# Gate and up products opened ahead of the turned signs, with the first tanh, a row's square and two forward scans moved

**Profile.** One profiled execution on the slowest core, in us unless ns is written; L12 is line 12 of the kernel. 1 busy time (PEld: TensorE's weight loads), 2 busy tenths in 40 slices (PEclk: granted clock), 3 DMA queues, 4 the chain that ended last, 5 costly groups with the idle time before them and its releaser, 6 DMA issues.

```text
span 577.6 us, 6137 instructions
## 1 busy us (share of the span) xinstructions
PE 404.5 (70%) x1878; PEld 185.7 (32%) x1878; DVE 497.4 (86%) x712; ACT 327.7 (57%) x628; POOL 360.9 (62%) x299
## 2 busy tenths in 40 slices
PE   0001139687739969979498999794979989997810
PEld 0000014233314434424143444342434433444500
DVE  2989758899999968999999689999987799586797
ACT  3752724555546887545578774447787635457405
POOL 2384695877776765766587467557685755535246
PEclk9999999889869979989889799897999999998555
DMA  7500011000024020001000110000000100130004
GB/s 246 220 18 9 11 54 38 18 18 19 19 78 177 19 74 18 30 8 39 18 18 19 73 39 18 19 18 30 27 1 1 37 0 0 58 131 0 0 1 111
DMA packets 14512, 25.04 MB, mean 43 GB/s; under 512 B 3152, under 2 KB 3344, under 8 KB 14480
## 3 DMA queue, kind: packets, MB, share of 16 engines
q1 hardware_dynamic: 13040, 24.62, 12.1%
q0 software_dynamic: 1440, 0.04, 0.7%
HBM read 20.42 MB, written 4.24 MB: 43 GB/s over the span
## 4 chain that ended last, share of the span: by engine, by line
DVE 40%; PE 20%; issue 18%; ACT 9%; POOL 7%; POOLq 0%; DVEq 0%; ACTq 0%
DVE F L1102 9%; DVE G L1109 6%; PE ps L891 3%; PE ps L893 3%; DVE F L1118 3%; PE ps L892 3%; DVE G L1134 3%; DVE ps L1126 2%; PE ps L1000 2%; PE ps L1001 2%; PE ps L1002 2%; DVE Tg L1343 2%; DVE Tg L1347 2%; DVE xs L1292 2%; ACT Tg L825 2%
## 5 line engine op out<-in xcount | busy, mean ns | idle before, releaser
L891 PE MATMUL ps<-base_hi,wg_hi 128*128 128x512 f16 x352 | 141.0, 401 | 59.1 <-POOL base_lo L444 28.1
L892 PE MATMUL ps<-base_lo,wg_hi 128*128 128x512 f16 x352 | 140.6, 400 | 0.0
L893 PE MATMUL ps<-base_hi,wg_lo 128*128 128x512 f16 x352 | 140.1, 398 | 0.0
L561 POOL TENSOR_TENSOR h_lo<-Tg,h_hi 128x512 f16<-128x512 f32 x44 | 51.8, 1177 | 89.4 <-ACT h_hi L843 89.3
L1000 PE MATMUL ps<-wd_hi,h_hi 128*128 128x512 f16 x176 | 69.5, 395 | 24.5 <-POOL h_lo L561 15.4
L843 ACT ACTIVATE h_hi<-Tg 128x512 f16<-128x512 f32 x44 | 27.7, 628 | 97.4 <-DVE Tg L1347 97.4
L1109 DVE TENSOR_TENSOR_SCAN G<-ps,F 128x512 f32<-128x512 f32 x64 | 78.9, 1275 | 1.1
L891 PEld LDWEIGHTS ps<-base_hi,wg_hi 128*128 128x128 f16 x352 | 35.8, 102 | 110.1 <-POOL base_lo L444 30.8
L1001 PE MATMUL ps<-wd_lo,h_hi 128*128 128x512 bf16 x176 | 69.5, 395 | 0.0
L1002 PE MATMUL ps<-wd_hi,h_lo 128*128 128x512 f16 x176 | 69.1, 393 | 0.0
L428 POOL TENSOR_TENSOR ekv<-E,vs 128x512 f32<-128x512 f32 x32 | 41.3, 1290 | 38.3 <-ACT vs L616 18.3
(11 more groups left out here) (169 smaller groups left out, 883.2 us busy)
## 6 DMA issues: line engine op xcount, KB each, us to landing
kbuf<-in_kT SPq DMA_DIRECT2D x32, 256.0 KB, 3.0
xTb<-in_xT SPq DMA_DIRECT2D x4, 1024.0 KB, 5.1
z<-in_x SPq DMA_DIRECT2D x4, 1024.0 KB, 9.8
out<-z SPq DMA_DIRECT2D x16, 256.0 KB, 2.6
h_lo<-in_gu_pack SPq DMA_DIRECT2D x1, 704.0 KB, 6.5
xf<-in_gu_scale SPq DMA_DIRECT2D x1, 704.0 KB, 7.8
z<-in_dn_pack SPq DMA_DIRECT2D x1, 640.0 KB, 11.4
h_hi<-in_dn_scale SPq DMA_DIRECT2D x1, 640.0 KB, 11.9
```

What stands on the lines that cost most here:

```text
L561: g.tensor_tensor(h_lo[:, j, :], Tg[:, j % 2, :], h_hi[:, j, :], ALU.subtract).then_inc(s["hidden_low"], 1)
L891: nc.tensor.matmul(dst, wg_hi[:, m, cols], base_hi[:, m, :], start=(m == 0), stop=False)
L892: nc.tensor.matmul(dst, wg_hi[:, m, cols], base_lo[:, m, :], start=False, stop=False)
L893: return nc.tensor.matmul(dst, wg_lo[:, m, cols], base_hi[:, m, :], start=False, stop=(m == CT - 1))
```

**Old kernel.**

| what | value |
|---|---|
| time, median of 3 | 578.45 us (578.03 to 579.86) |
| the profiled execution, its time and its span | 580.01 us, 577.6 us |
| VectorE (DVE) busy | 497.4 us, 86% |
| TensorE (PE) busy | 404.5 us, 70% |
| GpSimd (POOL) busy | 360.9 us, 62% |
| ScalarE (ACT) busy | 327.7 us, 57% |
| forward scan of E (L1102), mean of 32 | 1215 ns |
| forward scan of ekv (L1102), mean of 32 | 1198 ns |
| mean granted TensorE clock | 0.902 |

**Reference program.**

```python
def _bi_wkv(r, k, v, w, u, time_emb):
    ...
    def step(carry, x):
        a, b = carry
        ekv_t, ek_t = x
        a = a * decay + ekv_t
        b = b * decay + ek_t
        return ((a, b), (a, b))
    ...
    num = nf + nb - ekv + euk * vf
    den = df + db - ek + euk
    base = jax.nn.sigmoid(r.astype(jnp.float32)) * (num / jnp.maximum(den, 1e-08))
...
    gate_up = jnp.einsum('bsh,oh->bso', x, w_gu)
    gate, up = (gate_up[..., :I], gate_up[..., I:])
    h = jax.nn.silu(gate) * up
    y = jnp.einsum('bsi,hi->bsh', h, w_down)
    rms = jnp.sqrt(jnp.mean(y * y, axis=-1, keepdims=True) + EPS)
    return y / rms
...
    x = x + _L0_ffn_ref(_L0_cond_ref(x, side, side, w0, u0, cond), gate_up, down)
    x = x + _L1_ffn_ref(_L1_cond_ref(x, side, side, w1, u1, cond), ...)
```

```python
    xn = (x - mu) * jax.lax.rsqrt(var + LN_EPS) * ln_gamma + ln_beta
    input_sigs = jnp.sign(xf)
    cluster_scores = input_sigs @ cluster_sigs.T
    tile_scores = input_sigs @ tile_sigs.T
```

**Modification.** On TensorE, in batches 1 to 3, three of the four gate products of pair 0 now come first, then the transposed signs, then three of the up products, then the last gate and the last up. On ScalarE the tanh of a batch's first gate goes from behind the copied signs to right behind the tanh of the last row's x1; the square of the fourth row's y goes to the start of the third row; deviations and the normalising of the third row change place. GpSimd takes the fourth row's root first in the third row. On VectorE the two forward scans of the next batch's first step go from the first pair into the fourth row, in front of the mixed row, and the beta addition of that row goes behind the mixed row; the backward scans stay.

```diff
--- before.py
+++ after.py
@@ -511,6 +511,8 @@
             def rows(t, first=True, second=True, cap=None, weigh=None):
 
                 c, c1 = t % TC, (t - 1) % TC
+                if first and c == TC - 2 and t < NCH - TC:
+                    y_root(t + 1)
                 if second:
                     g.wait_ge(s["variance_ready"], t)
                     g.tensor_tensor(stat[:, RSTD, c1:c1 + 1], stat[:, VAREPS, c1:c1 + 1], half[:, :], ALU.pow).then_inc(s["variance_root"], 1)
@@ -518,8 +520,6 @@
                     y_root(t)
                 if first and c >= 2 and t < NCH - TC:
                     residual(t)
-                    if c + 1 < TC:
-                        y_root(t + 1)
                 if second and t < NCH:
                     g.wait_ge(s["normalised"], t)
                     g.tensor_tensor(xf[:, c1, :], xf[:, c1, :], gam[:, :], ALU.mult).then_inc(s["gamma_applied"], 1)
@@ -714,6 +714,16 @@
                 a.wait_ge(s["y_squares_summed"], t + 1)
                 a.activation(stat[:, SSQEPS, c:c + 1], stat[:, SSQ, c:c + 1], ACT.Copy, scale=1.0 / C, bias=1e-6 / 64.0).then_inc(s["y_mean_square"], 1)
 
+            def gate_tanh(b, j):
+
+                e = PAIRS * b + j
+                a.wait_ge(s["gate_ready"], e + 1)
+                if j >= 2:
+                    a.wait_ge(s["hidden_low"], e - 1)
+                elif b > 0:
+                    a.wait_ge(s["hidden_low"], PAIRS * b)
+                a.activation(Tg[:, j % 2, :], ffn_bank(j, 0), ACT.Tanh, scale=2.0).then_inc(s["silu_tanh_ready"], 1)
+
             def rows(t, first=True, second=True, third=True, mixes=(None, None, None, None)):
 
                 b, c, c1 = t // TC, t % TC, (t - 1) % TC
@@ -739,7 +749,7 @@
                     if second:
                         normalise()
                 elif c == TC - 2:
-                    deviations(t - 1)
+                    y_squares(t + 1)
                 if first:
                     if mixes[3] is not None:
                         exponentials(shares[mixes[3]])
@@ -754,9 +764,9 @@
                         squares(mixes[2])
                     if not final and c == TC - 2:
                         signs(t - 2)
-                        normalise()
-                        y_squares(t + 1)
+                        deviations(t - 1)
                     elif not final and c == TC - 1:
+                        gate_tanh(b + 1, 0)
                         deviations(t - 1)
                         signs(t - 2)
                         normalise()
@@ -766,6 +776,7 @@
                         y_squares(t + 1)
                     if not final and c == TC - 2:
                         split_base(b + 1, splits(b, PAIRS + c))
+                        normalise()
                 if first and c + 1 < TC:
                     q1_row(t + 1)
 
@@ -814,21 +825,12 @@
                 if weigh is not None and steps[weigh][2] == 0:
                     tanh_x(*steps[weigh][:2])
 
-            def gate_tanh(b, j):
-
-                e = PAIRS * b + j
-                a.wait_ge(s["gate_ready"], e + 1)
-                if j >= 2:
-                    a.wait_ge(s["hidden_low"], e - 1)
-                elif b > 0:
-                    a.wait_ge(s["hidden_low"], PAIRS * b)
-                a.activation(Tg[:, j % 2, :], ffn_bank(j, 0), ACT.Tanh, scale=2.0).then_inc(s["silu_tanh_ready"], 1)
-
             for b in range(B):
                 mix(b, -1)
                 if b > 0:
                     copy_signs(TC * (b - 1))
-                gate_tanh(b, 0)
+                else:
+                    gate_tanh(b, 0)
                 for j in range(PAIRS):
                     e = PAIRS * b + j
                     if b > 0 and j < TC - 1:
@@ -956,13 +958,16 @@
 
                         pe.wait_ge(s["hidden_ready"], e)
                         pe.wait_ge(s["quotient_rows"], TC * b - 1)
+                        for m in range(CT - 1):
+                            pe.wait_ge(s["input_low"], CT * b + m + 1)
+                            product(0, 0, m)
+                        turn_signs(TC * (b - 1))
                         pe.wait_ge(s["mixed_ready"], TC * b - 1)
-                        for m in range(CT):
-                            pe.wait_ge(s["input_low"], CT * b + m + 1)
-                            for part in range(2):
-                                last = product(0, part, m)
-                                if m == CT - 1:
-                                    last.then_inc(s[("gate_ready", "up_ready")[part]], 1)
+                        for m in range(CT - 1):
+                            product(0, 1, m)
+                        pe.wait_ge(s["input_low"], CT * (b + 1))
+                        product(0, 0, CT - 1).then_inc(s["gate_ready"], 1)
+                        product(0, 1, CT - 1).then_inc(s["up_ready"], 1)
                     else:
                         for part in range(2):
                             if j >= 2:
@@ -1006,7 +1011,8 @@
                             turn_quotient(t + i)
                     if c == (1 if b == B - 1 else TC - 1):
                         turn_quotient(TC * b + TC - 1)
-                turn_signs(TC * b)
+                if b == B - 1:
+                    turn_signs(TC * b)
 
             for t in range(NCH - TC, NCH):
                 score(t)
@@ -1088,6 +1094,10 @@
                 nc.vector.tensor_scalar(E[:, :], kbuf[:, n % 2, :], 30.0, None, ALU.min).then_inc(s["side_capped"], 1)
 
             def scans(k):
+                forward(k)
+                backward(k)
+
+            def forward(k):
 
 
                 b, m, l = steps[k]
@@ -1101,6 +1111,11 @@
                         v.wait_ge(s["exp_value_ready"], shares[k] + 1)
                     nc.vector.tensor_tensor_scan(F[:, i, dst, :], d.broadcast_to([P, T]), src[:, :], 0.0,
                                                  ALU.mult, ALU.add).then_inc(s["forward_scanned"], 1)
+            def backward(k):
+
+                b, m, l = steps[k]
+                i = k % 2
+                d = decay_ps[:, (l * CT + m) * B + b:(l * CT + m) * B + b + 1]
                 v.wait_ge(s["forward_scanned"], 2 * k + 2)
                 nc.vector.tensor_scalar(edge_ps.unsqueeze(2), F[:, i, :, T - 1:T], turn[:, l, m, b:b + 1], None,
                                         ALU.mult).then_inc(s["edge_set"], 1)
@@ -1247,11 +1262,14 @@
                     nc.vector.tensor_tensor(xf[:, c2, :], xf[:, c2, :], bet[:, :], ALU.add).then_inc(s["beta_applied"], 1)
 
                 early = first and c >= 2 and t < NCH - TC
+                ahead = early and c == TC - 1
                 if early:
                     x1()
                 if start:
                     start()
-                if third:
+                if ahead:
+                    forward(mixing(t // TC + 1, 0)[0])
+                elif third:
                     shift()
                 add_own(w)
                 if first and not early:
@@ -1267,9 +1285,13 @@
                     nc.vector.scalar_tensor_tensor(xf[:, c, :], y_bank(t), 1.0, xf[:, c, :], ALU.add, ALU.mult,
                                                    accum_out=stat[:, SUM, c:c + 1]).then_inc(s["mixed_ready"], 1)
                     first_factor(r)
+                    if ahead:
+                        shift()
                 second_factor(r)
                 gate_input(r)
-                if scan is not None:
+                if scan is not None and not first and t % TC == 0:
+                    backward(scan)
+                elif scan is not None:
                     scans(scan)
 
             def split_base(b, ms):
```

**Effect.** The kernel now needs 1.7% more time.

The changed kernel takes 588.58 us (588.34 to 588.91) beside 578.97 us for the kernel before in the same comparison. The ratio is 1.0167, 95% interval 1.0147 to 1.0186: slower by 9.6 us. The profiled execution took 588.34 us, with a span of 586.3 us. In these views the SiLU product is L1365, the hidden product L1369, the tanh of a gate L725, the own weight L1133, the beta addition L1262, the copy of the signs L798, and gate and up products are L893 to L895.

A forecast was written before the change was run, and what follows sets the result against it. ScalarE's chain from the second gate's tanh to the own weight was taken to set the end. Three hand-overs gave +3 us at full clock or +10 us at half, mixed about +4.5 us: 583.0 us, range 573.5 to 589.0 us.

The forecast's parts named there:

- The wait for the first tanh goes: VectorE, each hand-over: the 2.89 us wait goes, SiLU product 1.6 us sooner, but this does not set the end.
- The end hangs on the second gate's tanh: Hand-over: own weight at 223.57 us follows ScalarE's chain, running back 5.3 us to that tanh at 217.99 us.
- The beta addition behind the scans: VectorE, hand-over: beta addition near 213.2 us, 1.9 us later, holds the signs, so pair 1 starts 1.1 us later.
- The clock: TensorE, after idling about 4.7 us: pair 1's twelve gate products may take 5.1 us instead of 2.6 us.
- two cases: Each hand-over's sum: +0.9 us at full clock or +3.4 us at half; thrice, +3 or +10 us; mixed, about +4.5 us.
- the case of +10 us: TensorE at half clock behind the gap: +3.4 us per hand-over, +10 us over three.
- The moved scans as the root of the late start: Hand-over: signs wait for the beta addition put behind scans and mixed row, 1.9 us later; pair 1 1.1 us later.
- The other way round: Second tanh holds nothing up; VectorE keeps 1.6 us plus part of a 1.18 us wait: 571 us; faster given 0.30.

**Why the prediction had the way right and the size wrong.**

A hand-over is where one batch's rows meet the next batch's pairs, and there are three. Pair 0 and pair 1 are a batch's first two gate and up products. The score is TensorE's product with the signs of the batch's first row, the second tanh is that of pair 1's gate, and the own weight is VectorE's product with the own exponential, for which ScalarE's chain behind that tanh is needed.

The main cause of the 9.6 us: the change moves TensorE's idle gap from in front of pair 0 to a place behind it, in front of the first row's score, and pair 1's gate, on whose tanh ScalarE's chain to the own weight hangs, then runs its first products at half rate. The gap before that score is 4.24 us at each of the three hand-overs, the granted clock behind it is 0.50 (1.2 GHz), and the way from the score to the second tanh grows from 3.37 to 5.06, 6.01 and 4.68 us, 5.6 us together; a later start of the score adds 2.2 us. With 18 products added in that gap, the way is 3.38 us again and the kernel takes 583.29 us instead of 588.58 us. With pair 1's gate taken ahead of the score it takes 576.07 us, less than the 578.85 us of the kernel before beside it.

- **The wait for the first tanh goes, and it does not set the end.** Right. The 2.89 us of VectorE's idle time are gone, the first SiLU product starts 1.12 us sooner, or 1.76 us after taking off the 0.64 us by which this trace already ran behind (forecast 1.6 us), and the own weight still starts later, at 226.66 us instead of 223.57 us.
- **The end hangs on the second gate's tanh, through ScalarE's chain to the own exponential.** Right. The own weight starts 5.51 to 5.59 us after the second tanh in both kernels, whatever the tanh's own time.
- **The beta addition behind the scans delays the copied signs, and the score and pair 1 with them, by 1.1 us.** The mechanism is right. With VectorE's part alone on the kernel before (the two forward scans ahead of the mixed row, the beta addition behind it), ScalarE waits 2.83 us for that addition, the score comes 1.84 us later and the kernel takes 591.04 us. In the full change the later score is worth 0.82, 0.18 and 1.19 us, less than 1.1 us at two of the three hand-overs and 2.2 us together.
- **The clock.** This is the step that failed. I named two cases, +3 us at full clock and +10 us at half, and gave a number between them, about +4.5 us, which neither case makes: in it the clock counts for less than 2 us, and it measured 5.6 us. The trace of the kernel before already showed gaps of 4.64, 3.83 and 3.46 us, each with the half rate behind it, and the new gap was reckoned at 4.7 us; it measured 4.24 us, and the half rate came at all three hand-overs. What those rows spoke for was the case of +10 us. The term's size was off too: I took all twelve gate products at half rate, 2.5 us each time, where 1.69, 2.64 and 1.30 us were lost, because the clock came back after about seven, eleven and four to five products.
- **The moved scans as the root of the late start.** Only half the story, and I had told it as the whole. With VectorE's part of the change put back, and the rest kept, the kernel still takes 587.65 us: there the score starts only 0.2 us later at the first hand-over, but TensorE, having opened pair 0 before the signs, is done some 3 us sooner and stands idle for 3.62 us, and the clock falls. So the new orders on TensorE, ScalarE and GpSimd are together enough to make the costly gap. Whether TensorE's is enough alone is not shown: in that kernel ScalarE's new order has the copied signs 1.1 us later than before.
- **The other way round**, that VectorE keeps its gain at 571 us, did not happen. Part of such a gain is there once pair 1's gate is freed from the copied signs: that kernel takes 2.8 us less than the kernel before, with VectorE's new order kept.

The Trainium skill, "TensorE: Matmul & The Clock Gate", section "Wait — 56ns, not 53.3ns?", states 426.7 ns from one 512-column product to the next while the array is cold and 215.7 ns once it is warm. The trace agrees: the starts behind the gap are 0.43 us apart, and 0.22 us once the clock is back.

What stays open: the hand-overs account for 7.6 us of the 9.6 us. The changed kernel's trace brings 0.64 us from the first batch, where the programs do the same, and such a lag differs between traces without an order that I could see (0.3 to 1.8 us in the experiments). The spans of the two profiled executions differ by 8.7 us; the one of the kernel before took 580.01 us, 1.0 us more than its median. TensorE's new order, ScalarE's, and the early square and root of the fourth row were not tried alone; VectorE's wait of 1.18 us for that root is gone from the trace.

**What to carry to other kernels.**

Work pulled ahead on an engine that runs its program in order did not remove its idle time here; it moved it behind the work. Ask what stands next in that engine's queue, which semaphore it waits for, and who waits for the product after it: here a score that nothing critical waited for held back the gate on the critical chain, and moving it behind that gate gained 12.5 us on the changed kernel. Where the engine is TensorE, price the moved gap with the clock behind it, as the trace at hand shows it for gaps of that length, and where a forecast has two cases, state the likelier one and not their mean.

**What I had not expected of the hardware.**

- Products of no use made the kernel 5.3 us faster: 18 of them in 4.05 us of the gap kept the granted clock at 1.00.
- The same gap does not cost the same. Behind 4.24 us of idle time the three hand-overs lost 1.69, 2.64 and 1.30 us. With VectorE's part put back they lost 1.70, 1.34 and 2.63 us behind 3.62 us. With VectorE's part alone the clock fell behind a gap of 2.71 us, in a stretch whose pair 0 had already begun at half rate; with pair 1's gate ahead of the score it stayed full behind 1.65 us.
- A longer gap can cost less than a shorter one. The kernel before idled 3.46 us in front of its third hand-over's pair 0 and began it at half rate. With VectorE's part alone that gap was 3.98 us, and the whole of pair 0 ran at a granted clock of 1.00:

```profile
438.58 0.40 PE L905 MATMUL ps<-identh,sgn 128*128 128x128 bf16 x4 [3.98 <-ACT sgn L707]
438.83 0.38 PE L891 MATMUL ps<-base_hi,wg_hi 128*128 128x512 f16 x1
439.04 0.38 PE L892 MATMUL ps<-base_lo,wg_hi 128*128 128x512 f16 x1
```
